# The end of a prologue in another order: last attention product, transposes, residuals and low weights

## Chip, cores and metric

One Trainium2 chip, one of its cores. The metric is the device time of one execution in microseconds; the time of a kernel is the median of several executions. Before the change it is 117.39 us (3 runs, 117.33 to 117.61).

## The reference

The input x has 64 sequences of 32 steps with 128 features, `cond` is 64 x 128. Four layers, each added to x: an attention whose probabilities are the difference of two softmaxes, an LSTM, a plain recurrence with tanh, and a second LSTM.

```
X  = concatenate([broadcast(X1), X2])           # X1 = cond, X2 = x
A2 = (X2 @ Wq2 + bq2) @ (X2 @ Wk2 + bk2).T * s  # per sequence, 32 x 32
A  = softmax(A2) - alpha * softmax(A1)          # A1 from X1 alone
x  = x + A @ (X @ Wv + bv)
...
def step(carry, xw_t):                          # LSTM, h0 = cond, c0 = 0
    prev_h, prev_c = carry
    a = xw_t + prev_h @ Wh                      # xw = x @ Wx + b
    i, f, o = sigmoid(a[:, :3H]);  g = tanh(a[:, 3H:])
    next_c = f * prev_c + i * g
    next_h = o * tanh(next_c)
x = x + lstm1(x);  x = x + rnn(x);  x = x + lstm3(x)
```

## The kernel before

The kernel is written engine by engine. Each engine runs its own list of instructions in the order of the code, and semaphores are the only tie between lists, so the order in the code is the order in time on each engine.

The **prologue** computes the attention in four chunks c = 0 to 3 of 16 sequences (512 columns of 128 partitions each). For a chunk, TensorE projects q and k (`project_qk`), multiplies them to scores (`scores`), projects v (`project_v`), and in `attend(c)` multiplies v with the transposed probabilities. ScalarE copies q, k and v out of PSUM (`q_out`, `k_out`, `v_out`) and takes the exponentials. VectorE does the rest of the softmax, transposes the probabilities in four blocks of 32 x 32 per chunk (`transposed(c, ...)`), and adds the product of `attend(c)` to the input (`residual(c, steps, done)`), which writes `x_run`, the running x. Chunks 0 and 1 are added for all 32 steps at once (512 elements per partition), chunks 2 and 3 first for the first 8 steps alone (`EARLY`, 128 elements); the other 24 steps are added inside the recurrence. The product of chunk c lies in PSUM bank 4, 2, 5, 3.

Three preparations for the recurrence lie in the same stretch. TensorE writes the bias of the first LSTM's first two steps into their PSUM banks (`bias_half(L1, 0, 0)` and `(L1, 0, 1)`), adds the product with the first hidden state (`first_product`), and then, once all early residuals are there, the product with x (`gates_from_x(L1, 0, ...)`, L755). ScalarE scales the weights into `WHhi` (float16) and `WXs`. VectorE computes `WHlo`, the remainder of the scaled weights in float16, in two parts: `weights_low(0)` for the first LSTM (512 elements), `weights_low(1)` inside the recurrence. TensorE waits for the first part (`wlo_ready` of 1) at the head of turn k = 0 of its recurrence loop, ahead of the bias of the second pair of steps (L749). Two memsets on VectorE clear the cell states, each in a PSUM bank.

The **recurrence** is one loop over pairs of steps in which the three recurrent layers run shifted against each other. One step of an LSTM goes through all engines: TensorE's products, ScalarE's sigmoids (L322) and tanh (L331), VectorE's `ig_fc` (L580) and cell (L586), ScalarE's tanh of the cell, VectorE's hidden state as high and low float16 (L592, L619), and back to TensorE.

Of the kernel before, what the change touches and what calls it, by code (L numbers as in the profile page):

```python
# [5 lines left out]
def attention_then_stacked_recurrences(nc, xT_in, small_in, wqk_in, wv_in, gate_bias_in, wh_in, wx_in, out):  # L6
# [21 lines left out]
    D, B, S = xT_in.shape  # L28
    P = 128
    GB = P // S  # L30
# [13 lines left out]
    EARLY = 8  # L44
# [5 lines left out]
    with ctx:  # L50
# [3 lines left out]
        def sem(name):  # L54
            return ctx.enter_context(nc.semaphore(name))
# [85 lines left out]
        v_ps, v_ready = sem("v_in_psum"), sem("v_ready")  # L141
# [3 lines left out]
        x1_first, x1_ready = sem("x1_first_pair_ready"), sem("x1_ready")  # L145
# [241 lines left out]
        def _(dve):  # L387
# [33 lines left out]
            def less_first(c):  # L421
                g = slice(c * CG, (c + 1) * CG)
                dve.wait_ge(sm_2, c + 1)
                if c == 0:
                    dve.wait_ge(p1_ready, 1)
                nc.vector.tensor_tensor(prob[:, g, :], sc_d[:, g, :],
                                        p1[:, g].unsqueeze(2).to_broadcast([P, CG, S]),
                                        ALU.subtract).then_inc(sm_prob, 1)

            def transposed(c, js):  # L430
                g = slice(c * CG, (c + 1) * CG)
                dve.wait_ge(sm_prob, c + 1)
                if c == 0:
                    dve.wait_ge(probT_zero, 1)
                for j in js:
                    q = slice(j * S, (j + 1) * S)
                    nc.vector.transpose(probT[q, g, q], prob[q, g, :]).then_inc(pT_ready, 1)  # L437

            def residual(c, steps, done):
                if steps.start == 0:  # L440
                    dve.wait_ge(o_ps, c + 1)
                nc.vector.tensor_tensor(x_run[:, steps, c * CB:(c + 1) * CB].rearrange("p t b -> p b t"),  # L442
                                        bank[B_O[c]][:, :].rearrange("p (b t) -> p b t", t=S)[:, :, steps],
                                        xT[:, c * CT:(c + 1) * CT].rearrange("p (b t) -> p b t", t=S)[:, :, steps],
                                        ALU.add).then_inc(done, 1)
# [28 lines left out]
            def weights_low(n):  # L474
                lo, hi = W_PARTS[n]
                dve.wait_ge(whi_ready, n + 1)
                nc.vector.scalar_tensor_tensor(out=WHlo[:, lo:hi, :], in0=WH[:, lo:hi, :],
                                               scalar=upf[:, 0:1].bitcast(f32), in1=WHhi[:, lo:hi, :],
                                               op0=ALU.mult, op1=ALU.subtract).then_inc(wlo_ready, 1)
# [81 lines left out]
            over_sum(3)  # L561
            less_first(3)
            transposed(2, range(GB))
            residual(0, slice(0, S), x1_ready)
            transposed(3, range(GB))
            weights_low(0)
            dve.wait_ge(sm_d, NC)
            nc.vector.memset(L1.c, 0.0).then_inc(state_zero, 1)
            nc.vector.memset(L3.c, 0.0).then_inc(state_zero, 1)
            residual(1, slice(0, S), x1_ready)  # L570
            residual(2, slice(0, EARLY), x1_first)
            residual(3, slice(0, EARLY), x1_first)

            def cell_terms(L, t):
                if not 0 <= t < S:
                    return
                dve.wait_ge(L.g_r, t + 1)
                if t == 0:
                    dve.wait_ge(state_zero, 2)
                nc.vector.tensor_tensor(L.igfc[:, :, :], L.gates[:, 0:2, :], L.g_and_c, ALU.mult).then_inc(L.igfc_r, 1)  # L580
# [79 lines left out]
        def _(pe):  # L660
# [14 lines left out]
            def project_v(c):  # L675

                if c >= 2:
                    pe.wait_ge(v_ready, c - 1)
                elif c == 1:
                    pe.wait_ge(s1_ready, 1)  # L680
                else:
                    pe.wait_ge(scale_chain, 1)
                for g in range(CG):
                    mm(bank[B_V[c % 2]][:, g * D:(g + 1) * D], xT[:, c * CT + g * P:c * CT + (g + 1) * P], wv[:, 1, :],
                       start=g == 0, stop=False, skip_group_check=True)
                if c == 0:
                    pe.wait_ge(rows_ready, 3)
                    pe.wait_ge(v1_moved, 16 * 3)
                mm(bank[B_V[c % 2]][:, :], group_rows[:, :],
                   v1_rows[:, c * CG:(c + 1) * CG, :].rearrange("r g d -> r (g d)"),  # L690
                   start=False, stop=True, skip_group_check=True).then_inc(v_ps, 1)
# [13 lines left out]
            def attend(c):  # L705
                pe.wait_ge(pT_ready, GB * (c + 1))
                pe.wait_ge(v_ready, c + 1)
                if c == 0:
                    pe.wait_ge(q_ready, NC)
                    pe.wait_ge(k_ready, NC)  # L710
                for g in range(CG):
                    last = mm(bank[B_O[c]][:, g * P:(g + 1) * P], v_tok[:, c * CG + g, :], probT[:, c * CG + g, :],
                              start=True, stop=True)
                last.then_inc(o_ps, 1)
# [31 lines left out]
            def bias_half(L, p, half):  # L746

                g = slice(2 * half, 2 * half + 2)
                mm(bank[L.banks[p % 2]][:, 2 * half * PB:(2 * half + 2) * PB], gate_bias[:, L.bias, :],  # L749
                   gate_cols[:, g, :].rearrange("r g n -> r (g n)"),  # L750
                   start=half == 0, stop=False, skip_group_check=True)
# [21 lines left out]
            def first_product(ps, w, gates):  # L773

                for g in gates:
                    mm(ps(g), WH[:, w + g, :], condTs[:, :], start=False, stop=False, skip_group_check=True)

            def gate_columns(L, t):
                bk, s = bank[L.banks[(t // 2) % 2]], t % 2
                return lambda g: bk[:, g * PB + s * B:g * PB + (s + 1) * B]  # L780
# [95 lines left out]
            attend(1)  # L876
            project_v(3)
            attend(2)
            pe.wait_ge(gb_chain, 5)
            pe.wait_ge(cols_scaled, 1)  # L880
            pe.wait_ge(v_ready, 3)
            bias_half(L1, 0, 0)
            bias_half(L1, 0, 1)
            pe.wait_ge(cond_ready, 1)
            first_product(gate_columns(L1, 0), L1.w0, (0, 1, 2, 3))
            attend(3)
            pe.wait_ge(wxs_ready, 1)
            pe.wait_ge(x1_ready, 2)
            pe.wait_ge(x1_first, NC - 2)
# [79 lines left out]
```

## Time and profile before

| | |
|---|---|
| median of 3 runs | 117.39 us (117.33 to 117.61) |
| the profiled execution | 117.51 us, of which the span from first to last instruction is 115.7 us |
| mean granted clock of TensorE | 0.996 |
| busy: TensorE, VectorE, ScalarE, GpSimd | 90%, 76%, 60%, 21% of the span |
| prologue, to the first input products of the recurrence | 0 to 27.96 us |

Times in the rows are microseconds from the start of the span. PE is TensorE's matmul, PEld its weight load, DVE is VectorE, ACT ScalarE. A row of a timeline joins equal instructions that follow each other: the second number is the time from the start of the first to the end of the last of them, and x is how many. Consecutive instructions of one engine can overlap in the records, so the distance from start to start may be less than a duration. A product in float32 is recorded as two matmuls each. What stands in brackets is the idle time of the engine just before the row, and what released it. The chain of waits is the line of work that ended last, followed back from the end; "issue" in it is time in which the engine waited for nothing that the profile shows.

### The profile page before, as it was taken

The numbers are of one execution on the slowest core, as the hardware profiler recorded it, in microseconds if no ns is written. First come the engines' busy times: TensorE is split into PE (matmuls) and PEld (weight loads), VectorE is DVE, ScalarE is ACT, GpSimd is POOL, SyncE is SP. The second block draws the span as 40 slices with busy tenths as digits, with TensorE's granted clock in tenths as the row PEclk, the third lists the DMA queues.
The fourth block names the chain that finished last, engine by engine and source line by source line (L and its number), as shares of the span: only waits on it lengthen the run. The fifth ranks groups of instructions, "written<-read, shape, count | busy, mean of one in ns | idle before, by whom it ended". The sixth has DMA issues, their size and how long they took to land.

```text
span 115.7 us, 3970 instructions
## 1 busy us (share of the span) xinstructions
PE 104.4 (90%) x1470; PEld 86.0 (74%) x1470; DVE 87.9 (76%) x452; ACT 69.6 (60%) x347; POOL 24.8 (21%) x53
## 2 busy tenths in 40 slices
PE   6799999998798999999999999999999999996840
PEld 2144557887696989889898898988989889784610
DVE  0006599996688889898898988989889898895541
ACT  5048657891444767658676586766866668674430
POOL 7842800000010130311303213032030320303110
PEclk9999999999999999999999999999999999999998
DMA  2993510000000000001001001010000000000000
GB/s 59 264 372 111 162 59 3 0 6 0 0 0 6 3 4 25 23 0 31 16 7 28 3 23 28 1 31 0 23 27 1 23 9 26 23 6 23 0 23 23
DMA packets 3934, 4.24 MB, mean 37 GB/s; under 512 B 620, under 2 KB 3020, under 8 KB 3916
## 3 DMA queue, kind: packets, MB, share of 16 engines
q1 hardware_dynamic: 3772, 3.87, 10.6%
q8 instruction: 11, 0.18, 0.7%
q10 hardware_dynamic: 144, 0.13, 0.5%
q14 instruction: 7, 0.06, 0.2%
HBM read 2.90 MB, written 1.05 MB: 34 GB/s over the span
## 4 chain that ended last, share of the span: by engine, by line
DVE 55%; PE 24%; ACT 8%; issue 5%; DMA 4%
DVE ig_fc L580 13%; DVE bank L586 11%; PE bank L672 7%; DVE hlo L619 6%; PE bank L770 5%; DVE h L600 5%; DVE hhi L592 5%; DMA wqk<-wqk_in 4%; ACT gates L322 4%; PE bank L755 4%; DVE x_run L612 3%; DVE h2lo L606 3%; DVE x_run L442 3%; DVE probT L437 3%; PE bank L764 2%
## 5 line engine op out<-in xcount | busy, mean ns | idle before, releaser
L755 PE MATMUL bank<-x_run,WXs 128*128 128x128 f32 x256 | 38.2, 285 | 1.1 <-DVE x_run L612 0.6
L755 PEld LDWEIGHTS bank<-x_run,WXs 128*128 128x128 f32 x256 | 32.3, 192 | 2.1 <-DVE x_run L612 1.0
L322 ACT ACTIVATE gates<-bank 128x128 f32<-128x128 f32 x64 | 17.7, 277 | 15.2 <-PE bank L770 11.9
L580 DVE TENSOR_TENSOR ig_fc<-gates,bank 128x128 f32<-128x128 f32 x64 | 18.3, 286 | 8.6 <-ACT bank L331 8.1
L764 PE MATMUL bank<-hhi,WHhi 128*128 128x64 f16 x248 | 23.0, 193 | 1.2 <-DVE hhi L592 1.1
L764 PE MATMUL bank<-hhi,WHlo 128*128 128x64 f16 x248 | 22.7, 193 | 0.0
L347 ACT ACTIVATE bank<-bank 128x64 f32<-128x64 f32 x64 | 13.3, 208 | 11.7 <-DVE bank L586 9.6
L764 PEld LDWEIGHTS bank<-hhi,WHhi 128*128 128x128 f16 x248 | 17.7, 97 | 2.9 <-DVE hhi L592 2.2
L229 POOL TENSOR_TENSOR x_run<-x_run,h 128x128 f32<-128x128 f32 x15 | 7.4, 492 | 56.4 <-DVE h L600 56.4
L770 PE MATMUL bank<-hlo,WHhi 128*128 128x64 f16 x248 | 17.8, 195 | 1.6
L764 PEld LDWEIGHTS bank<-hhi,WHlo 128*128 128x128 f16 x248 | 16.9, 98 | 0.4
L749 PE MATMUL bank<-gate_cols,gate_bias 96*128 96x256 bf16 x64 | 17.0, 274 | 0.0
L586 DVE TENSOR_TENSOR bank<-ig_fc 128x64 f32<-128x64 f32 x64 | 14.7, 230 | 1.2
L619 DVE TENSOR_TENSOR hlo<-h,hhi 128x64 f16<-128x64 f32 x62 | 13.8, 223 | 1.7
L592 DVE TENSOR_TENSOR hhi<-gates,bank 128x64 f16<-128x64 f32 x62 | 13.5, 217 | 2.0 <-ACT bank L347 1.7
L338 ACT ACTIVATE gates<-bank 128x64 f32<-128x64 f32 x64 | 14.3, 223 | 0.0
L331 ACT ACTIVATE bank<-bank 128x64 f32<-128x64 f32 x64 | 14.0, 219 | 0.0
L600 DVE TENSOR_TENSOR h<-gates,bank 128x64 f32<-128x64 f32 x64 | 13.7, 214 | 0.3 <-ACT bank L347 0.3
L770 PEld LDWEIGHTS bank<-hlo,WHhi 128*128 128x128 f16 x248 | 10.7, 98 | 3.9 <-DVE hlo L619 3.3
L224 POOL TENSOR_TENSOR x_run<-x_run,h 128x128 f32<-128x128 f32 x16 | 7.8, 490 | 23.4 <-DVE h L600 23.0
L355 ACT ACTIVATE h<-bank 128x64 f32<-128x64 f32 x32 | 7.1, 222 | 6.3 <-PE bank L770 6.2
L672 PE MATMUL bank<-xT,wqk 128*128 128x512 f32 x16 | 7.9, 613 | 0.8 <-DMA wqk<-wqk_in 0.8
(106 smaller groups left out, 160.5 us busy)
## 6 DMA issues: line engine op xcount, KB each, us to landing
xT<-xT_in SPq DMA_DIRECT2D x4, 256.0 KB, 5.8
out<-x_run SPq DMA_DIRECT2D x16, 64.0 KB, 1.6
WH<-wh_in SPq DMA_DIRECT2D x1, 576.0 KB, 6.2
WX<-wx_in SPq DMA_DIRECT2D x1, 576.0 KB, 4.6
wv<-wv_in SPq DMA_DIRECT2D x1, 256.0 KB, 5.0
gb_in<-gate_bias_in SPq DMA_DIRECT2D x1, 144.0 KB, 6.3
small<-small_in SPq DMA_DIRECT2D x1, 130.5 KB, 4.7
wqk<-wqk_in ACTq DMA_DIRECT2D x1, 128.0 KB, 5.0
```

The costliest lines, as they stand in the source:

```text
L322: nc.scalar.activation(L.gates[:, 0:2, :], pair_cols(L.banks[(t // 2) % 2], 0, 2, t % 2), ACT.Sigmoid, scale=unscale).then_inc(L.if_r, 1)
L338: nc.scalar.activation(L.gates[:, 2:3, :], pair_cols(bk, 2, 3, s), ACT.Sigmoid, scale=unscale)
L580: nc.vector.tensor_tensor(L.igfc[:, :, :], L.gates[:, 0:2, :], L.g_and_c, ALU.mult).then_inc(L.igfc_r, 1)
L586: nc.vector.tensor_tensor(L.c, L.igfc[:, 0, :], L.igfc[:, 1, :], ALU.add).then_inc(L.c_r, 1)
L592: nc.vector.tensor_tensor(L.hhi[:, :], L.gates[:, 2, :], L.tc, ALU.mult).then_inc(L.hhi_r, 1)
L600: nc.vector.tensor_tensor(L.h[:, t % 4, :], L.gates[:, 2, :], L.tc, ALU.mult).then_inc(L.h_r, 1)
L619: nc.vector.tensor_tensor(L.hlo[:, :], L.h[:, t % 4, :], L.hhi[:, :], ALU.subtract).then_inc(L.hlo_r, 1)
L672: mm(bank[qk_bank(c, which)][:, :], wqk[:, which, :], xT[:, cols], start=True, stop=True).then_inc(done, 1)
L749: mm(bank[L.banks[p % 2]][:, 2 * half * PB:(2 * half + 2) * PB], gate_bias[:, L.bias, :], gate_cols[:, g, :].rearrange("r g n -> r (g n)") ...
L755: last = mm(bank[L.banks[p % 2]][:, g * PB:(g + 1) * PB], WXs[:, L.w0 + g, :], x_of(p), start=False, stop=False, skip_group_check=True)
L764: mm(ps(g), part[:, w + g, :], hhi[:, :], start=False, stop=False, skip_group_check=True)
L770: last = mm(ps(g), WHhi[:, w + g, :], hlo[:, :], start=False, stop=True, skip_group_check=True)
```

## The change

Two lists are reordered; no instruction is added or removed. On VectorE the transposes of chunk 3 come ahead of residual 0, then residuals 0, 1 and 2, the two memsets, residual 3, and `weights_low(0)` last. On TensorE `attend(3)` comes ahead of the bias and first products, and one wait that its own waits include is dropped.

```
             transposed(2, range(GB))
+            transposed(3, range(GB))
             residual(0, slice(0, S), x1_ready)
-            transposed(3, range(GB))
-            weights_low(0)
+            residual(1, slice(0, S), x1_ready)
+            residual(2, slice(0, EARLY), x1_first)
             dve.wait_ge(sm_d, NC)
             nc.vector.memset(L1.c, 0.0).then_inc(state_zero, 1)
             nc.vector.memset(L3.c, 0.0).then_inc(state_zero, 1)
-            residual(1, slice(0, S), x1_ready)
-            residual(2, slice(0, EARLY), x1_first)
             residual(3, slice(0, EARLY), x1_first)
+            weights_low(0)
...
             attend(2)
+            attend(3)
             pe.wait_ge(gb_chain, 5)
             pe.wait_ge(cols_scaled, 1)
-            pe.wait_ge(v_ready, 3)
             bias_half(L1, 0, 0)
             bias_half(L1, 0, 1)
             pe.wait_ge(cond_ready, 1)
             first_product(gate_columns(L1, 0), L1.w0, (0, 1, 2, 3))
-            attend(3)
             pe.wait_ge(wxs_ready, 1)
```

VectorE's list at the end of the prologue, before the change. L437 are the transposes (probT is the transposed, prob the plain probabilities), L442 the residuals (16x32 for all steps, 16x8 for the first eight), L477 the low weights; the MEMSETs clear the cell states, and L580 is the first operation of the recurrence. In brackets stand the semaphores that a row waits for:

```order
L437 STREAM_TRANSPOSE probT<-prob 32x4x32 [waits prob_ready]
L437 STREAM_TRANSPOSE probT<-prob 32x4x32 x3
L442 TENSOR_TENSOR x_run<-bank,xT 128x16x32 [waits attn_in_psum]
L437 STREAM_TRANSPOSE probT<-prob 32x4x32 [waits prob_ready]
L437 STREAM_TRANSPOSE probT<-prob 32x4x32 x3
L477 SCALAR_TENSOR_TENSOR WHlo<-WH,upf,WHhi 128x512 [waits WHhi_ready]
L568 MEMSET bank 128x64 [waits scores_less_max]
L569 MEMSET bank 128x64
L442 TENSOR_TENSOR x_run<-bank,xT 128x16x32 [waits attn_in_psum]
L442 TENSOR_TENSOR x_run<-bank,xT 128x16x8 [waits attn_in_psum] x2
L580 TENSOR_TENSOR ig_fc<-gates,bank 128x128 [waits cell_state_zeroed,g1_ready]
```

The same place after the change:

```order
L437 STREAM_TRANSPOSE probT<-prob 32x4x32 [waits prob_ready]
L437 STREAM_TRANSPOSE probT<-prob 32x4x32 x3
L437 STREAM_TRANSPOSE probT<-prob 32x4x32 [waits prob_ready]
L437 STREAM_TRANSPOSE probT<-prob 32x4x32 x3
L442 TENSOR_TENSOR x_run<-bank,xT 128x16x32 [waits attn_in_psum] x2
L442 TENSOR_TENSOR x_run<-bank,xT 128x16x8 [waits attn_in_psum]
L569 MEMSET bank 128x64 [waits scores_less_max]
L570 MEMSET bank 128x64
L442 TENSOR_TENSOR x_run<-bank,xT 128x16x8 [waits attn_in_psum]
L477 SCALAR_TENSOR_TENSOR WHlo<-WH,upf,WHhi 128x512 [waits WHhi_ready]
L580 TENSOR_TENSOR ig_fc<-gates,bank 128x128 [waits cell_state_zeroed,g1_ready]
```

The second transposes moved ahead of the first residual, and the low weights moved from ahead of the memsets and three residuals to behind all residuals.

TensorE's list at the same place, before. L712 is `attend` (the first two rows are `attend(2)`), L749 the bias, L776 the first products, L755 the input products:

```order
L712 MATMUL bank<-probT,v_tok 128x128 [waits v_ready,probT_ready]
L712 MATMUL bank<-probT,v_tok 128x128 x3
L749 MATMUL bank<-gate_cols,gate_bias 128x256 [waits v_ready,gate_cols_scaled,gate_bias_chain]
L749 MATMUL bank<-gate_cols,gate_bias 128x256
L776 MATMUL bank<-condTs,WH 128x64 [waits scaled_condition_ready]
L776 MATMUL bank<-condTs,WH 128x64 x3
L712 MATMUL bank<-probT,v_tok 128x128 [waits v_ready,probT_ready]
L712 MATMUL bank<-probT,v_tok 128x128 x3
L755 MATMUL bank<-x_run,WXs 128x128 [waits x1_first_pair_ready,x1_ready,WXs_ready]
```

And after:

```order
L712 MATMUL bank<-probT,v_tok 128x128 [waits v_ready,probT_ready]
L712 MATMUL bank<-probT,v_tok 128x128 x3
L712 MATMUL bank<-probT,v_tok 128x128 [waits v_ready,probT_ready]
L712 MATMUL bank<-probT,v_tok 128x128 x3
L749 MATMUL bank<-gate_cols,gate_bias 128x256 [waits gate_cols_scaled,gate_bias_chain]
L749 MATMUL bank<-gate_cols,gate_bias 128x256
L776 MATMUL bank<-condTs,WH 128x64 [waits scaled_condition_ready]
L776 MATMUL bank<-condTs,WH 128x64 x3
L755 MATMUL bank<-x_run,WXs 128x128 [waits x1_first_pair_ready,x1_ready,WXs_ready]
```

`attend(3)` moved from behind the first products to behind `attend(2)`, so the bias products now stand behind its two waits. The lists of ScalarE, GpSimd and the DMA queue are the same.

## Rows read from the trace of the kernel before

**Rows 1.** The page: span, TensorE's busy time, and the chain by engine.

```profile
span 115.7 us, 3970 instructions
...
PE 104.4 (90%) x1470; PEld 86.0 (74%) x1470; DVE 87.9 (76%) x452; ACT 69.6 (60%) x347; POOL 24.8 (21%) x53
...
DVE 55%; PE 24%; ACT 8%; issue 5%; DMA 4%
```

**Rows 2.** The chain of waits, 22.8 to 29.1: start, duration, what.

```profile
22.81 0.31 DVE probT L437
...
23.15 1.03 DVE x_run L442
...
25.00 0.31 DVE probT L437
...
25.34 0.75 DVE WHlo L477
...
26.11 0.11 DVE bank L568
...
27.82 0.14 issue
27.96 1.14 PE bank L755 x8
```

**Rows 3.** VectorE's timeline, from windows within 24 to 30.

```profile
24.04 1.27 DVE L437 STREAM_TRANSPOSE probT<-prob 32x128 f32<-32x128 f32 x4
...
26.20 1.04 DVE L442 TENSOR_TENSOR x_run<-bank,xT 128x512 f32<-128x512 f32 x1
...
26.20 1.25 DVE L442 TENSOR_TENSOR x_run<-bank,xT 128x512 f32<-128x512 f32 x2
...
27.08 0.73 DVE L442 TENSOR_TENSOR x_run<-bank,xT 128x128 f32<-128x128 f32 x2
...
27.44 0.38 DVE L442 TENSOR_TENSOR x_run<-bank,xT 128x128 f32<-128x128 f32 x1
...
29.55 0.29 DVE L580 TENSOR_TENSOR ig_fc<-gates,bank 128x128 f32<-128x128 f32 x1 [1.74 <-ACT bank L331]
```

**Rows 4.** TensorE's timeline of matmuls, 24.2 to 28.9.

```profile
24.23 1.16 PE L712 MATMUL bank<-probT,v_tok 128*128 128x128 f32 x8
25.23 0.38 PE L749 MATMUL bank<-gate_cols,gate_bias 96*128 96x256 bf16 x2
25.45 1.00 PE L776 MATMUL bank<-condTs,WH 128*128 128x64 f32 x8
26.29 1.11 PE L712 MATMUL bank<-probT,v_tok 128*128 128x128 f32 x8
27.96 1.13 PE L755 MATMUL bank<-x_run,WXs 128*128 128x128 f32 x8 [0.56 <-DVE x_run L442]
28.92 0.28 PE L749 MATMUL bank<-gate_cols,gate_bias 96*128 96x256 bf16 x1
```

**Rows 5.** TensorE's timeline of weight loads, at 25.1 and 28.8.

```profile
25.12 0.21 PEld L749 LDWEIGHTS bank<-gate_cols,gate_bias 96*128 96x128 bf16 x2
...
28.81 0.10 PEld L749 LDWEIGHTS bank<-gate_cols,gate_bias 96*128 96x128 bf16 x1
```

**Rows 6.** ScalarE's timeline, and one weight load that ScalarE released.

```profile
15.30 0.69 ACT L257 ACTIVATE qT<-bank,small 128x512 f32<-128x512 f32 x1 [0.29 <-PE bank L672]
...
16.05 0.35 PEld L701 LDWEIGHTS bank<-kT,qT 128*32 128x32 f32 x32 [0.76 <-ACT qT L257]
...
22.66 1.28 ACT L308 ACT_TABLE_LOAD   x1
...
24.34 0.60 ACT L267 ACTIVATE v_tok<-bank 128x512 f32<-128x512 f32 x1 [0.19 <-PE bank L689]
...
25.55 0.81 ACT L273 ACTIVATE WXs<-WX,upf 128x640 f32<-128x640 f32 x1
```

**Rows 7.** TensorE's next idle time, before step 1 of the recurrence.

```profile
30.66 0.20 PE L764 MATMUL bank<-hhi,WHhi 128*128 128x64 f16 x1 [0.79 <-DVE hhi L592]
```

More of the change, by code:

```diff
@@ L563, in _ @@
             transposed(2, range(GB))
+            transposed(3, range(GB))
             residual(0, slice(0, S), x1_ready)
-            transposed(3, range(GB))
-            weights_low(0)
+            residual(1, slice(0, S), x1_ready)
+            residual(2, slice(0, EARLY), x1_first)
             dve.wait_ge(sm_d, NC)
@@ L569, in _ @@
             nc.vector.memset(L3.c, 0.0).then_inc(state_zero, 1)
-            residual(1, slice(0, S), x1_ready)
-            residual(2, slice(0, EARLY), x1_first)
             residual(3, slice(0, EARLY), x1_first)
+            weights_low(0)
             def cell_terms(L, t):
@@ L878, in _ @@
             attend(2)
+            attend(3)
             pe.wait_ge(gb_chain, 5)
             pe.wait_ge(cols_scaled, 1)
-            pe.wait_ge(v_ready, 3)
             bias_half(L1, 0, 0)
@@ L885, in _ @@
             first_product(gate_columns(L1, 0), L1.w0, (0, 1, 2, 3))
-            attend(3)
             pe.wait_ge(wxs_ready, 1)
```

## The prediction

> **What bounds the kernel now.** I read three views, in this order. The page first [rows 1]: the execution spans 115.7 us on one core, TensorE is 90% busy, and the chain that ended last is mostly VectorE (55%) with TensorE (24%). Shares over the whole span say nothing about the prologue's end, so the second view is the chain of waits around the edit [rows 2]. There the reader is to see one unbroken line of VectorE work: the transposes of chunk 2, the residual of chunk 0 at 23.15, the transposes of chunk 3, the low weights at 25.34 (0.75 us), the two memsets at 26.11, three residuals up to 27.82, then 0.14 us until TensorE starts the input products at 27.96. From there the chain goes on into step 0 of the first recurrence. So TensorE's start at 27.96 is the date that everything behind it hangs on, and it is set by the last early residual.
>
> The third view is each engine's own timeline, because the chain names only the last releaser. VectorE [rows 3]: residual 1 starts at 26.20 and lasts 1.04 us, but residual 2 starts before it ends, at 27.08, 0.88 behind residual 1's start; the two together end at 26.20 + 1.25 = 27.45, so residual 2 lasts 0.37. Residual 3 starts at 27.44, with no such overlap. TensorE's row says why [rows 4]: attend(3) starts at 26.29 and ends at 27.40, so residual 3 was waiting for its product. In other words two lines end within a tenth or so of each other: VectorE's own work, and TensorE's bias, first products and attend(3), which stand in the order "bias, first products, attend(3)". TensorE then idles 0.56 us before 27.96 [rows 4].
>
> **The change on VectorE.** The edit takes the low weights (0.75 us, start to next start 26.11 - 25.34 = 0.77) from in front of three residuals and puts them behind. Nothing is added or removed. Counting from 23.15, where residual 0 stands now and the transposes of chunk 3 will stand:
> Transposes: four at 0.33 start to start (25.34 - 25.00 = 0.34 for the last, 23.15 - 22.81 = 0.34 likewise) [rows 2], so 23.15 + 1.33 = 24.48.
> Residuals 0 and 1: 0.89 and 0.88 start to next start (24.04 - 23.15 for residual 0, 27.08 - 26.20 for residual 1) [rows 2, 3]. Residual 1 starts at 25.37, residual 2 at 26.25.
> Residual 2 and the two memsets: residual 2 lasts 0.37; if the memset must wait for its end it starts at 26.64, if it may overlap as residual 2 overlapped residual 1 (by 0.16) it starts at 26.46. The memsets cost 0.09 together (26.20 - 26.11) [rows 2, 3]. Residual 3 starts between 26.55 and 26.73 and, at 0.38, ends between 26.93 and 27.11.
> It needs attend(3), worked out next, which is done at 26.34: no wait. With the 0.14 us of hand-over [rows 2], VectorE would let TensorE start between 27.07 and 27.25. I take the later, since the nearest row with a memset, the one behind the low weights, shows no overlap (25.34 + 0.75 = 26.09, memset at 26.11) [rows 2].
>
> **The overlap.** The row shows it: the second start is 0.88 behind the first although the first lasts 1.04 [rows 3]. The Trainium skill, page "VectorE: DVE Perf Modes", section "The DRAIN you can't avoid", says that the next operation does not start until the pipe has emptied, but adds that one that isn't held starts earlier. By its first sentence residual 1 would start a full duration behind residual 0, which is a rival below; by the row it does not.
>
> **The change on TensorE.** attend(3) moves ahead of the two bias products and the first products. Its place is behind attend(2), 25.23 [rows 4]. It needs the chunk's transposes (all done by 24.48, above) and v_out(3) on ScalarE, which ends at 24.34 + 0.60 = 24.94 [rows 6]. ScalarE to TensorE takes about 0.06 (the q copy ends at 15.30 + 0.69 = 15.99, the weight load it releases starts at 16.05) [rows 6]; so 25.00, against the first weight load behind attend(2) at 25.12 [rows 5]. The wait is met with 0.12 to spare. That is the thinnest margin of this case: what queues behind it on TensorE is all that follows. Then: attend 25.23 to 26.23 (24.23 to 25.23 is 1.00 for the same form); bias and first products 26.23 to 27.29 (25.23 to 26.29 is 1.06) [rows 4]. attend(3)'s last result is out at 25.23 + 1.11 = 26.34. TensorE is busy without a gap until 27.29; then come the input products, whose residuals were done by 27.25. **TensorE's queue now sets the date: 27.29, not VectorE.** The gain is 27.96 - 27.29 = **0.67 us**, not the 0.77 that was taken from VectorE's line, and it stays 0.67 whether the memset overlaps or not. The wait for v_ready of 3 that is dropped costs nothing, since attend(3) waits for 4.
>
> **What is late next.** The low weights now run behind residual 3, from at most 27.13 to 27.88. TensorE's first wait for them is ahead of the next bias product, whose weight load stands at 28.81 now and would at 28.14 [rows 5]: 0.26 to spare, less about 0.1 for the hand-over, and behind that product TensorE idles 0.79 us before the hidden state comes [rows 7], so even a small miss is covered. The first user on VectorE is the step's product of gates and cell state, which stands at 29.55 behind 1.74 us of idle [rows 3], and moves to 28.88: a full microsecond after the low weights. The last scaled input weights on ScalarE end at 25.55 + 0.81 = 26.36 [rows 6], long before step 0. No DMA is issued in the moved part. Once step 0 has started, all work is relative to it, so I carry the 0.67 to the end whole.
>
> **The sum.** The profiled execution took 117.51 us (span 115.7 and 1.8 around it); 117.51 - 0.67 = 116.84. It lies 0.12 above the median of 117.39, so the median becomes 117.39 - 0.67 = 116.72, about **116.7 us**.
>
> **Rivals.**
> 1. VectorE still binds: if residuals 0, 1 and 2 don't overlap in their new neighbourhood, residual 1 starts at 24.48 + 1.05 = 25.53, residual 2 at 26.58, residual 3 at 26.58 + 0.39 + 0.09 = 27.06 and ends at 27.44, TensorE starts at 27.58, and the gain is 0.38: 117.0 us. Against it: both rows of this form show 0.88 to 0.89 from its start to the next one. The first sentence of the Trainium skill quoted above would give this time.
> 2. A bit more than forecast: if the first products, which now run straight into the input products, let these start earlier than attend(3) started behind them, VectorE's 27.07 is the floor and the gain 0.89: 116.5 us. Against it: nothing moved shortens a product, and `attend` of chunk 2 and the block behind it are spaced as counted above [rows 4].
> 3. The gain is given back: the recurrence holds a date that doesn't move. The candidates are the low weights and the scaled input weights, both worked out above with margins of 0.2 us and over 1 us. Then the time stays near 117.4. Against it: from 27.96 on I found no preparation of ScalarE and no DMA load in the chain.
> 4. **Slower.** attend(3) in front of the bias products makes all of TensorE wait for v_out(3), where before some 1.06 us of other work covered it. A start of v_out(3) later by d costs d - 0.12; from d = 0.79 on the whole gain is gone, and from d = 1.14 on the kernel is slower by over 0.35. One more table load of the kind that stands ahead of it (1.28 us [rows 6]) in its way would do it: d = 1.28, TensorE starts at 28.45, 117.9 us. Against it: ScalarE's order is unchanged and v_out(3) is released by TensorE's projection (idle 0.19 before it), which isn't moved.
>
> **Chances.** The forecast 0.76, rival 1 0.07, rival 2 0.05, rival 3 0.09, rival 4 0.03. A difference of 0.3% (0.35 us) is about what a measurement of this kernel can tell from none. The forecast and rival 2 lie below 117.04, and rival 1 with 117.0 on the line, so I count 0.05 of its 0.07 as faster: faster 0.86, within 0.3% 0.11, slower 0.03. The range reaches from rival 2 to just past rival 1, with the 0.1 by which runs differ: 116.4 to 117.1.
>
> **What the changed profile would show.** VectorE: eight transposes in a row to about 24.48, residual 0 to 1 at 0.89, residual 3 ending at or before 27.11 and starting without waiting for TensorE. TensorE: attend(3) at 25.23 with no idle before it, input products at 27.29 with none either, where 0.56 stood. ScalarE: the first gates at 28.45 in place of 29.12, the rest shifted alike. Wrong would be: an idle of TensorE at 25.2 released by ScalarE (rival 4); a release of the input products by a residual (rival 1); a first gate moved by 0.67 and an end that isn't (rival 3).

## The result, and the profile after

The changed kernel takes 116.72 us (median of nine executions) against 117.35 for the kernel before (also nine); the ratio is 0.9939, 95% interval 0.9912 to 0.9967, so between 0.4 and 1.0 us less. Some executions take about 3 us more (here two of the changed kernel, 119.92 and 119.98, and further down the profiled ones of e2, e3 and e6); all ratios leave them out. The profiled execution took 116.70 us with a span of 114.9, where the one before had 117.51 and 115.7.

TensorE's matmuls from attend(2) on, in the changed kernel; this answers to [rows 4]:

```profile
24.17 2.05 PE L712 MATMUL bank<-probT,v_tok 128*128 128x128 f32 x16
26.06 0.38 PE L749 MATMUL bank<-gate_cols,gate_bias 96*128 96x256 bf16 x2
26.28 1.00 PE L776 MATMUL bank<-condTs,WH 128*128 128x64 f32 x8
27.25 1.13 PE L755 MATMUL bank<-x_run,WXs 128*128 128x128 f32 x8
```

`attend(2)` and `attend(3)` are one row of 16, with no idle time before or in it, and the row of the input products has lost its bracket: the 0.56 us of idle is gone. VectorE's list over the same time, which answers to [rows 3], and its row at the first step:

```profile
21.76 2.64 DVE L437 STREAM_TRANSPOSE probT<-prob 32x128 f32<-32x128 f32 x8
24.43 2.19 DVE L442 TENSOR_TENSOR x_run<-bank,xT 128x512 f32<-128x512 f32 x3
26.64 0.11 DVE L569 MEMSET bank<- 128x64 f32 x1
26.71 0.11 DVE L570 MEMSET bank<- 128x64 f32 x1
26.72 0.38 DVE L442 TENSOR_TENSOR x_run<-bank,xT 128x128 f32<-128x128 f32 x1
26.94 0.73 DVE L477 SCALAR_TENSOR_TENSOR WHlo<-WH,upf,WHhi 128x512 f16<-128x512 f32 x1
28.84 0.29 DVE L580 TENSOR_TENSOR ig_fc<-gates,bank 128x128 f32<-128x128 f32 x1 [1.17 <-ACT bank L331]
```

The low weights end at 27.67, inside an idle time that is still 1.17 us long. The first gates on ScalarE start at 28.41, where they started at 29.12.

Different executions begin their prologue up to 0.8 us apart, since the first weights land at other times, so a date from one trace can't be set against one from another to a tenth. What can be compared is a distance within a trace. From the start of attend(2) on TensorE to the start of the input products it was 27.96 - 24.23 = 3.73 us before [rows 4], and is 27.25 - 24.17 = **3.08** now: 0.65 less. The rest, from the input products to the last sum on VectorE, is 85.03 before and 84.94 after, from these two rows (of before, then of after):

```profile
112.99 0.22 DVE L655 TENSOR_TENSOR x_run<-x_run,h 128x64 f32<-128x64 f32 x1
```

```profile
112.19 0.22 DVE L655 TENSOR_TENSOR x_run<-x_run,h 128x64 f32<-128x64 f32 x1
```

So the span's 0.8 us are 0.65 of the edit, 0.06 of an earlier start (24.23 against 24.17), and 0.09 behind it. The 0.09 isn't the edit's: e8 below, which has the old order, takes 84.93 for the same stretch.

One thing doesn't fit the forecast. The chain of waits of the changed kernel puts TensorE alone on the path here:

```profile
24.24 1.98 PE bank L712 x16
26.23 0.22 PE bank L749 x2
26.45 0.84 PE bank L776 x8
27.29 1.11 PE bank L755 x8
28.39 0.02 issue
28.41 0.28 ACT gates L322
```

But in TensorE's rows the first products start at 26.28 and the input products at 27.25, 0.97 later, where the same block took 26.29 - 25.45 = 0.84 before [rows 4]. There are 0.13 us that no view calls a wait: a matmul's end in the records is modelled, and the modelled end of the first products (26.28 + 1.00 = 27.28) covers the gap. Residual 3 ends at 26.72 + 0.38 = 27.10, and 27.10 plus the hand-over of 0.14 [rows 2] is 27.24. That points to VectorE as the last to come, by 0.13. Experiments e3 to e5 were made for this.

### The profile page after: what moved, and what is told of

It reads as the page before. It is cut to its first block, busy times and chain, and to the rows that moved or that the text cites. A ratio compares the mean times of both kernels' runs of the same rounds, so it can differ in the third digit from the quotient of the medians.

```text
span 114.9 us, 3970 instructions
## 1 busy us (share of the span) xinstructions
PE 103.7 (90%) x1470; PEld 85.9 (75%) x1470; DVE 87.7 (76%) x452; ACT 69.5 (61%) x347; POOL 24.8 (22%) x53
## 4 chain that ended last, share of the span: by engine, by line
DVE 47%; PE 32%; ACT 9%; issue 5%; DMA 4%
DVE ig_fc L580 13%; DVE bank L586 11%; PE bank L672 7%; DVE hlo L619 6%; DVE h L600 5%; PE bank L770 5%; DVE hhi L592 5%; DMA wqk<-wqk_in 4%; ACT gates L322 4%; PE bank L755 4%; PE bank L712 4%; PE bank L684 3%; DVE x_run L612 3%; DVE h2lo L606 3%; PE bank L764 2%
## 5 line engine op out<-in xcount | busy, mean ns | idle before, releaser
L755 PE MATMUL bank<-x_run,WXs 128*128 128x128 f32 x256 | 38.2, 285 | 0.6 <-DVE x_run L612 0.6
L755 PEld LDWEIGHTS bank<-x_run,WXs 128*128 128x128 f32 x256 | 32.3, 192 | 1.4 <-DVE x_run L612 1.0
L580 DVE TENSOR_TENSOR ig_fc<-gates,bank 128x128 f32<-128x128 f32 x64 | 18.3, 285 | 8.0 <-ACT bank L331 7.4
L749 PE MATMUL bank<-gate_cols,gate_bias 96*128 96x256 bf16 x64 | 17.0, 274 | 0.0
```

The source lines that it names most:

```text
L755: last = mm(bank[L.banks[p % 2]][:, g * PB:(g + 1) * PB], WXs[:, L.w0 + g, :], x_of(p), start=False, stop=False, skip_group_check=True)
```

## The experiments

Distances are from the start of attend(2) to the start of the input products, in the profiled execution of each kernel. They are good to 0.02: kernels whose stretch should be the same agree to that (3.73 and 3.72 in before and e8; 2.95 in both e3 and e9, although e3 reaches this stretch 3 us later than e9).

### e1: VectorE's half alone

The changed kernel with TensorE's list put back:

```
             attend(2)
-            attend(3)
             pe.wait_ge(gb_chain, 5)
             pe.wait_ge(cols_scaled, 1)
+            pe.wait_ge(v_ready, 3)
...
             first_product(gate_columns(L1, 0), L1.w0, (0, 1, 2, 3))
+            attend(3)
```

> VectorE's list as in the changed kernel, TensorE's as before. Theory A, two lines of equal length end here and both had to be shortened: attend(3) still runs 26.3 to 27.4 behind the bias and first products, residual 3 waits for it with VectorE idle, and the input products start at 27.9 to 28.0 as before; ratio to the kernel before 1.000. Theory B, the low weights on VectorE were the bound and the TensorE half is decoration: input products at 27.25 as in the changed kernel, ratio 0.994.

Measured: ratio 0.9997 (0.9967 to 1.0027). Distance 3.72. VectorE now waits where it didn't:

```profile
26.71 0.11 DVE L570 MEMSET bank<- 128x64 f32 x1
27.37 0.38 DVE L442 TENSOR_TENSOR x_run<-bank,xT 128x128 f32<-128x128 f32 x1 [0.55 <-PE bank L712]
...
27.89 1.13 PE L755 MATMUL bank<-x_run,WXs 128*128 128x128 f32 x8 [0.56 <-DVE x_run L442]
```

Theory A holds, B falls. Moving the low weights by itself buys 0.55 us of idle time on VectorE and nothing that shows, since residual 3 waits for attend(3), which ends behind 1.06 us of bias and first products.

### e2: TensorE's half alone

The kernel before with TensorE's list changed, which is the changed kernel with VectorE's list put back:

```
             attend(2)
+            attend(3)
             pe.wait_ge(gb_chain, 5)
             pe.wait_ge(cols_scaled, 1)
-            pe.wait_ge(v_ready, 3)
...
             first_product(gate_columns(L1, 0), L1.w0, (0, 1, 2, 3))
-            attend(3)
```

> TensorE's list as in the changed kernel, VectorE's as before. Theory A: attend(3) waits for the transposes, which end at 25.3, starts at about 25.4 with some 0.2 us of idle on TensorE, and residual 3 no longer waits for it but starts inside residual 2's end; it ends at 27.7, input products at 27.8, a gain of 0.1 to 0.15, ratio 0.999. Theory C, TensorE's order alone did it: input products at 27.25, ratio 0.994.

Measured: ratio 0.9993 (0.9962 to 1.0024). TensorE's rows:

```profile
27.33 2.30 PE L712 MATMUL bank<-probT,v_tok 128*128 128x128 f32 x16
29.47 0.38 PE L749 MATMUL bank<-gate_cols,gate_bias 96*128 96x256 bf16 x2
29.69 1.00 PE L776 MATMUL bank<-condTs,WH 128*128 128x64 f32 x8
30.92 1.13 PE L755 MATMUL bank<-x_run,WXs 128*128 128x128 f32 x8 [0.23 <-DVE x_run L442]
```

Distance 3.59, 0.14 less than before, as theory A had it: the sixteen products take 2.30 in place of 2.05, because attend(3) waits 0.25 for the late transposes, and the residuals take VectorE's full time. The halves bring 0.01 and 0.14 alone and 0.65 together.

### e6 and e10: the low weights back among the residuals

Against the changed kernel, e6 first; in e10 the low weights stand one place further ahead, in front of the memsets:

```
-            residual(3, slice(0, EARLY), x1_first)
             weights_low(0)
+            residual(3, slice(0, EARLY), x1_first)
```

> The changed kernel, but the low weights stand directly ahead of residual 3. Theory A: their 0.73 to 0.77 us lies fully on the path again, input products at 28.0, the whole gain gone: ratio 1.000 to the kernel before. Theory C (TensorE's order sets the date and has slack to absorb the low weights): input products at 27.3 to 27.5, ratio 0.995 to 0.996.

> The changed kernel with the low weights between residual 2 and the memsets. Theory G, what an operation of VectorE costs on the line depends on whether it may overlap its neighbours: low weights start inside residual 2 (0.22 to 0.24 behind its start), the memset waits for their end (0.77 behind their start), so input products come 0.61 later than in the changed kernel; between memset and residual 3 they cost 0.59. Rival: the low weights cost their 0.77 wherever they stand, as in the kernel before.

e6: ratio 1.0010 (0.9973 to 1.0047), distance 3.67, so 0.59 more than in the changed kernel where 0.75 was expected. e10 (one execution, 117.41 us): distance 3.64, 0.56 more, where theory G said 0.61 and its rival 0.77. VectorE's rows of e6, then of e10:

```profile
29.47 0.11 DVE L570 MEMSET bank<- 128x64 f32 x1
29.49 0.68 DVE L477 SCALAR_TENSOR_TENSOR WHlo<-WH,upf,WHhi 128x512 f16<-128x512 f32 x1
30.09 0.36 DVE L442 TENSOR_TENSOR x_run<-bank,xT 128x128 f32<-128x128 f32 x1
```

```profile
26.55 0.73 DVE L477 SCALAR_TENSOR_TENSOR WHlo<-WH,upf,WHhi 128x512 f16<-128x512 f32 x1
27.29 0.11 DVE L570 MEMSET bank<- 128x64 f32 x1
```

In e6 residual 3 starts 0.60 behind the low weights' start, inside their 0.68. In e10 the low weights start inside residual 2 (they stand at 26.55; residual 2 ends at 24.50 + 2.20 = 26.70), but the memset waits for their end. In the kernel before they touched neither neighbour and cost 0.77 [rows 2]. Put back among the residuals, the low weights cost 0.59 and 0.56 of the gain of 0.65, and theory C (slack on TensorE would absorb them) falls; what they cost on the line is 0.56 to 0.77, by who stands next to them.

### e7 and e8: v_out(3) late, in the changed kernel and in the one before

```
-            v_out(3)
             scaled(WHhi, WH, 1, whi_ready)
             scaled(WXs, WX, 1, wxs_ready)
+            v_out(3)
```

> The changed kernel, but ScalarE scales the second part of the weights (two operations, 0.72 us apart) ahead of v_out(3), which so ends at 26.1 in place of 24.9. Theory A: attend(3) stands in front of all that follows on TensorE, so TensorE idles about 1.1 us at 25.1 and the input products start about 1.0 us later, at 28.25; about 0.3 slower than the kernel before, ratio 1.003. Rival: the queue behind attend(3) has slack for it, ratio 0.994 to 0.996.

> The kernel before, with the same late v_out(3) (ends at 26.1 to 26.2). Theory A: there the bias and first products cover it, attend(3) starts at 26.29 or at most 0.05 later, input products at 28.0, ratio 1.000. Rival: a late v_out(3) costs by itself wherever attend(3) stands, ratio 1.009.

This is the rival that would have made the change a loss. e7: ratio 1.0028 (0.9996 to 1.0060), which is clearly behind the changed kernel's 0.9939 but doesn't by itself exclude 1; the distance is 27.80 - 23.79 = 4.01, 0.93 more than in the changed kernel and 0.28 more than in the one before. e8: ratio 1.0007 (0.9977 to 1.0038), distance 3.72. The copy and what waits for it, in e7:

```profile
25.05 0.58 ACT L267 ACTIVATE v_tok<-bank 128x512 f32<-128x512 f32 x1
...
25.77 1.13 PE L712 MATMUL bank<-probT,v_tok 128*128 128x128 f32 x8 [0.83 <-ACT v_tok L267]
```

and in e8:

```profile
25.41 0.57 ACT L267 ACTIVATE v_tok<-bank 128x512 f32<-128x512 f32 x1
...
26.20 1.11 PE L712 MATMUL bank<-probT,v_tok 128*128 128x128 f32 x8
```

The copy ends at 25.98 in e8 and nobody waits. The same lateness costs nothing in the old order and nearly a microsecond in the new one. The mechanism of rival 4 is real; in the changed kernel v_out(3) just isn't late.

### e3, e4, e5: which engine sets the date now

e3 puts the two memsets behind residual 3 and the low weights, e4 issues the pair of bias products twice (the same values again), e5 does both.

```
             residual(2, slice(0, EARLY), x1_first)
+            residual(3, slice(0, EARLY), x1_first)
+            weights_low(0)
             dve.wait_ge(sm_d, NC)
             nc.vector.memset(L1.c, 0.0).then_inc(state_zero, 1)
             nc.vector.memset(L3.c, 0.0).then_inc(state_zero, 1)
-            residual(3, slice(0, EARLY), x1_first)
-            weights_low(0)
...
             bias_half(L1, 0, 0)
             bias_half(L1, 0, 1)
+            bias_half(L1, 0, 0)     # e4 and e5
+            bias_half(L1, 0, 1)
```

> The changed kernel with the two memsets behind residual 3 and the low weights. Theory D, VectorE sets the date by about 0.13 us: residual 3 starts 0.22 to 0.25 behind residual 2, 0.24 earlier than now, and the input products start where TensorE's queue is free, at 27.12, 0.13 earlier than in the changed kernel; ratio to the kernel before 0.993. Theory E, TensorE's queue sets it as predicted: input products at 27.25 whatever VectorE does.

> The changed kernel with the pair of bias products issued twice (the second overwrites the first with the same values), 0.22 us more on TensorE ahead of the first products. Theory D (VectorE sets the date, TensorE has 0.13 of slack): input products 0.09 later than in the changed kernel, at 27.34. Theory E (TensorE sets it): 0.22 later, at 27.47.

> Memsets last and the bias products twice. Theory D: TensorE sets the date alone, so the second pair shows in full: input products 0.22 later than with the memsets last, at 27.34, the same as with the bias twice and the memsets where the change has them. Theory E says the same for this one; together with the run with the bias twice alone it tells how much slack there was.

e4 and e5 are one profiled execution each (116.50 and 116.06 us) and have no ratio.

| | distance, us | against the changed kernel |
|---|---|---|
| changed kernel | 3.08 | |
| e3, memsets last | 29.93 - 26.98 = 2.95 | -0.13 |
| e4, bias twice | 27.08 - 23.91 = 3.17 | +0.09 |
| e5, both | 26.64 - 23.47 = 3.17 | +0.09 |

All three are what theory D said, to 0.01, and e4 excludes theory E (+0.22). In e4 the first products start 0.84 ahead of the input products again, so the hidden gap of 0.13 on TensorE is gone:

```profile
25.80 0.60 PE L749 MATMUL bank<-gate_cols,gate_bias 96*128 96x256 bf16 x4
26.24 1.00 PE L776 MATMUL bank<-condTs,WH 128*128 128x64 f32 x8
27.08 1.11 PE L755 MATMUL bank<-x_run,WXs 128*128 128x128 f32 x8
```

In the changed kernel VectorE sets the date, and TensorE has 0.13 us to spare. With the memsets last, e3's ratio is 0.9948 (0.9923 to 0.9972): faster than the kernel before, but its 0.13 us over the changed kernel show in the trace alone, as the ratio can't tell the two apart.

### e9: a longer warm-up

```
-    WARM = 9
+    WARM = 11     # on top of e3
```

> Memsets last, and eleven warm-up products in place of nine, so that TensorE works until about 5.8 us, when the first weights land. Theory F, the executions that are about 3 us longer come from first projections at half speed (four products in 3.75 us, where others take 1.96) after a pause behind the warm-up: with no pause these executions become rarer or vanish, and the others stay as with the memsets last, 0.993 to 0.996 of the kernel before. Rival: the pause has nothing to do with it, long executions stay as frequent (some 2 in 12), and the two more products cost up to 0.5 us where the weights land early.

Ratio 0.9942 (0.9919 to 0.9964). None of its 12 executions was near 120 us; of the 17 of the kernel before that ran beside it, one was. That fits theory F but doesn't show it, as so few would be missed by chance too. Nor was the pause closed as F wanted: the warm-up was to last until 5.8 us, it ended at 4.97, and TensorE still idled 0.76 us before the first projection. Left open; the last section says what the slow starts have in common.

## Why the prediction was right, and the step that missed

The predicted time was 116.7 and the median is 116.72. The steps one by one:

**The bound before.** Two lines of nearly equal length, VectorE's residuals and TensorE's attend(3). Shown: e1 and e2 change one list each and gain 0.01 and 0.14.

**VectorE's sum.** Forecast: last early residual done at 26.93 to 27.11, the later value taken; measured 27.10, in a trace that runs 0.06 early, so 27.16 on the old dates. The memset did wait for residual 2's end (24.43 + 2.19 = 26.62, memset 26.64), as chosen. The small miss is in the residuals: three took 2.19, where 0.89 + 0.88 + 0.37 = 2.14 was counted. Why they are 0.02 to 0.03 further apart is open. They did overlap, so rival 1 fell; residual 0, and residuals 1 and 2 together:

```profile
24.43 1.07 DVE L442 TENSOR_TENSOR x_run<-bank,xT 128x512 f32<-128x512 f32 x1
...
25.34 1.29 DVE L442 TENSOR_TENSOR x_run<-bank,xT 128x512 f32<-128x512 f32 x2
```

Residual 1 starts 0.91 behind residual 0, inside its 1.07. With the exception that the Trainium skill makes for an operation that isn't held (page "VectorE: DVE Perf Modes", section "The DRAIN you can't avoid") the trace agrees.

**TensorE's sum, the step that missed.** The prediction said that TensorE's queue would set the date at 27.29 and that VectorE would be ready by 27.25. The term "attend 25.23 to 26.23, 1.00" was mis-sized: two attends in a row take 26.06 - 24.17 = 1.89 from the first's start to the bias, not 2.00. The 1.00 of [rows 4] isn't eight equal parts: in the trace of the changed kernel the second product of the row of 16 starts 0.21 behind the first and each later one 0.11 behind the last, so a row costs 0.10 extra once, at its head, and there is one head less now. TensorE's queue would be free at 26.28 + 0.84 = 27.12, 27.18 on the old dates. With VectorE 0.05 later and TensorE 0.11 earlier than forecast, the order of the two turned round; e3, e4 and e5 show it. The date came out nearly the same (27.25 + 0.06 = 27.31 against 27.29) since both sums lay so close together. The number was right with the wrong engine named as the one that sets it. This matters for the next edit: by the prediction, moving the memsets would have been useless (the gain "stays 0.67 whether the memset overlaps or not"), and it brings 0.13 us of this stretch. Rival 2 needed two things, a TensorE free earlier, which came, and a memset starting inside residual 2, which didn't.

**The late wait.** attend(3) found v_out(3) done with nothing idle before it. e7 and e8 show what would have come otherwise. In e7 the copy ends 25.63 - 23.79 = 1.84 behind the start of `attend(2)`, where it was 24.94 - 24.23 = 0.71 before: d is 1.13, and rival 4's rule gives 1.13 - 0.12 = 1.01. Against the 2.95 that TensorE alone needs (e3) the distance grew by 1.06; against the changed kernel it grew by only 0.93, as the 0.13 that TensorE had to spare went first.

**Nothing given back.** The low weights were done 1.17 us before VectorE's next work, and the stretch behind took 84.94 us against 85.03. Rival 3 fell.

## What to carry to other kernels

When an engine waits for another at the end of a stage, look at what the releasing engine itself was waiting for just before: here the last residual had waited for a product that stood behind work nobody needed yet, and either half of the edit was worth next to nothing without the other. Compare traces by distances from a common instruction, not by dates, and check start-to-start distances on TensorE against a stretch known to be free, since a short wait can hide under a modelled end. An early place in a queue pays only while its inputs are early too: in this stretch the gain of 0.65 turns into a loss of 0.28 when one copy comes 1.13 us late.

## What the runs showed of the hardware beyond that

Executions of one kernel differ by about 1 us (116.73 to 117.83 in 22 of the kernel before), and the traces show one place where such a difference arises, near the end. From the input products to the last sum (L655) it is 84.90 to 85.03 us in the traces of before, after, e2, e4, e5, e6, e8 and e10, and 85.62 to 85.81 in those of e1, e3, e7 and e9, which alone have a 5 as the third last digit of their row of granted clocks. The row of e7:

```profile
PEclk9999999999999999999999999999999999999596
```

and two stretches of e7, whose columns are: stretch, its length, busy time of TensorE, weight loads, VectorE, ScalarE and GpSimd, granted clock, DMA share, GB/s:

```profile
105.00:108.00 3.00, 2.24 (x24) 1.79 (x25) 1.93 (x11) 1.40 (x8) 0.00 (x0) 0.85 0.08 22
108.00:110.00 2.00, 2.00 (x20) 1.66 (x19) 0.56 (x3) 0.20 (x2) 0.49 (x1) 0.50 0.10 29
```

The granted clock was 0.50 there, the level of 1.2 GHz, with TensorE busy for all of it; from 100 to 105 it had been busy 4.10 of 5.00 us, about as in the kernel before (4.21), whose clock stayed at 1.00. The loss falls in that stretch: VectorE's instructions up to 79 us behind the input products stand within 0.03 us of where the changed kernel has them, and those from 83 us on are 0.8 us later. So about 0.8 us of difference between two executions can be the clock alone, more than the whole gain of this change. Why it fell that early in four of the twelve traces stays open.

The other difference is at the start. In e3 the first projections took 3.75 us, in the changed kernel 1.96, and in e10 something between (in this order):

```profile
5.57 3.75 PE L672 MATMUL bank<-xT,wqk 128*128 128x512 f32 x4 [0.55 <-DMA wqk<-wqk_in]
```

```profile
5.78 1.96 PE L672 MATMUL bank<-xT,wqk 128*128 128x512 f32 x4 [1.32 <-DMA wqk<-wqk_in]
```

```profile
5.33 2.48 PE L672 MATMUL bank<-xT,wqk 128*128 128x512 f32 x4 [0.32 <-DMA wqk<-wqk_in]
```

The profile prints a granted clock of 1.00 for all of these stretches, but at the start of a trace that is no measurement: a stretch for which the trace has no clock entry is printed as 1.00. The first entry of each trace is the full level, 2.4 GHz. It begins at 9.49, 10.07 and 10.33 us in e6, e3 and e2, the three with 3.75, and between 3.76 and 6.40 in the nine others. Where it begins inside the first projections, these change pace there: in e10 (6.40) the first two products start 0.99 apart and the last two 0.43; in e4 (5.68) it is 0.66 and 0.43, and the four take 2.11. In e3 all are 0.85 to 0.98 apart, and its second projections, at 10.80 and behind the entry, take 1.94 as in the changed kernel. Ahead of the entry the products take twice the time, which fits the lower level of 1.2 GHz: the slow first projections are the clock's. From the start of the first to the start of the second projections it is 10.80 - 5.57 = 5.23 us in e3 and 8.88 - 5.78 = 3.10 in the changed kernel; the other 0.9 of the 3 us comes behind that, and its cause stays open. Why the clock rose so late in three traces stays open: their nine warm-up products took 4.02 us, just as in the kernel before, where the entry begins at 5.46, in the pause behind them.
